# Order of the work in the last context-attention loop: scores first, projections in pairs and later, copies and residuals behind exponentials and maxima

**Profile.** One profiled execution on the slowest core, in us unless ns is written; L12 is line 12 of the kernel. 1 busy time (PEld: TensorE's weight loads), 2 busy tenths in 40 slices (PEclk: granted clock), 3 DMA queues, 4 the chain that ended last, 5 costly groups with the idle time before them and its releaser, 6 DMA issues.

```text
span 2515.0 us, 35672 instructions
## 1 busy us (share of the span) xinstructions
PE 2381.0 (95%) x13547; PEld 1710.8 (68%) x13556; DVE 1568.1 (62%) x2921; ACT 1313.9 (52%) x2253; POOL 898.1 (36%) x599
## 2 busy tenths in 40 slices
PE   8999998999999999999999999999899999998775
PEld 7555555855555588889899999999656565655542
DVE  5566664557667365877333333335788878886778
ACT  4556554255655434344444444444166666556677
POOL 3777777077677760200402202300140000031223
PEclk9999999999999999899999999999899999999887
DMA  2001001000100210000101101000333333420001
GB/s 82 13 13 26 13 13 47 14 13 13 26 13 9 76 56 13 30 6 1 51 18 35 34 1 43 10 1 1 95 79 82 90 87 85 96 61 21 1 1 34
DMA packets 55515, 88.12 MB, mean 35 GB/s; under 512 B 11944, under 2 KB 35888, under 8 KB 55344
## 3 DMA queue, kind: packets, MB, share of 16 engines
q1 hardware_dynamic: 55072, 85.70, 13.0%
q10 hardware_dynamic: 272, 0.13, 0.0%
HBM read 37.16 MB, written 2.10 MB: 16 GB/s over the span
## 4 chain that ended last, share of the span: by engine, by line
PE 82%; DVE 8%; ACT 6%; issue 2%; POOL 1%; DMA 1%; SPq 0%; another core or an unknown queue 0%; ACTq 0%; DVEq 0%; POOLq 0%
PE PS L85 81%; DVE s_nm L1775 2%; ACT a_P L608 2%; ACT a_QS L557 1%; POOL a_sum L780 1%; ACT x_E L2182 1%; DVE s_T L1748 0%; DVE x_sm L2261 0%; DVE x_rd L2236 0%; DVE s_Zd L1798 0%; DVE f_am L2453 0%; ACT f_Hq L2389 0%; DVE st_s L237 0%; DVE X L318 0%; PE PS L2073 0%
## 5 line engine op out<-in xcount | busy, mean ns | idle before, releaser
L780 POOL TENSOR_TENSOR a_sum<-a_sum,a_P 128x1024 f32<-128x1024 f32 x192 | 456.1, 2375 | 69.2 <-ACT a_P L608 45.4
L1296 DVE TENSOR_TENSOR m_gl<-m_g,m_gh 128x512 fp32r<-128x512 f32 x288 | 213.5, 741 | 419.0 <-ACT m_g L1161 419.0
L608 ACT ACTIVATE a_P<-PS 128x512 f32<-128x512 f32 x512 | 293.6, 600 | 278.2 <-PE PS L85 270.2
L1158 ACT ACTIVATE m_gh<-PS,cols 128x512 fp32r<-128x512 f32 x288 | 198.5, 689 | 447.4 <-PE PS L85 447.4
L655 DVE TENSOR_REDUCE a_nm<-PS 128x1 f32<-128x1024 f32 x256 | 301.5, 1216 | 131.3 <-PE PS L85 129.6
L1775 DVE TENSOR_REDUCE s_nm<-PS 128x1 f32<-128x512 f32 x512 | 331.0, 682 | 77.3 <-PE PS L85 74.6
L85 PE MATMUL PS<-m_w2h,m_gh 128*128 128x256 f32 x1152 | 322.2, 280 | 0.2 <-DVE X L1288 0.2
L85 PE MATMUL PS<-m_w2l,m_gh 128*128 128x256 f32 x1152 | 322.2, 280 | 0.0
L85 PE MATMUL PS<-m_w2h,m_gl 128*128 128x256 f32 x1152 | 322.0, 280 | 0.0
L1669 ACT ACTIVATE s_P<-PS 128x1024 f32<-128x1024 f32 x256 | 248.1, 1022 | 107.8 <-PE PS L85 107.4
L85 PE MATMUL PS<-a_P,a_V 128*64 128x512 f32 x1024 | 234.7, 600 | 5.0 <-ACT a_Z L581 5.0
(11 more groups left out here) (313 smaller groups left out, 4192.4 us busy)
## 6 DMA issues: line engine op xcount, KB each, us to landing
m_raw<-in_m_w SPq DMA_DIRECT2D x16, 1024.0 KB, 5.2
s_Q<-s_T SPq DMA_DIRECT2D x128, 128.0 KB, 2.4
s_K<-s_T SPq DMA_DIRECT2D x128, 128.0 KB, 2.4
a_KH<-a_KH SPq DMA_DIRECT2D x64, 128.0 KB, 2.4
a_wr<-in_w_qk SPq DMA_DIRECT2D x16, 256.0 KB, 2.9
X<-in_x SPq DMA_DIRECT2D x4, 512.0 KB, 6.2
a_P<-in_w_v SPq DMA_DIRECT2D x8, 256.0 KB, 5.8
m_raw<-in_c_w SPq DMA_DIRECT2D x2, 1024.0 KB, 10.6
```

The source lines that it names most:

```text
L608: e.activation(a_P[:, g % N_P, half * 512:half * 512 + 512], PS[:, s0 + half, :], ACT.Exp).then_inc(s["a_exp"], 1)
L780: e.tensor_tensor(o[:, :], a_P[:, (g - 1) % N_P, :] if k == 1 else o[:, :], a_P[:, g % N_P, :], ALU.add).then_inc(s["a_add"], 1)
L1158: e.activation(m_gh[r][:, :], PS[:, 4 + n % 3, :], func, bias=cols[:, bcol:bcol + 1]).then_inc(s["m_gh"], 1)
L1296: e.tensor_tensor(m_gl[r][:, :], m_g0[r][:, :], m_gh[r][:, :].bitcast(F32), ALU.subtract).then_inc(s["m_gl"], 1)
```

**Timings so far.**

| | before |
|---|---|
| median of 3 runs | 2515.51 us (2514.06 to 2516.83) |
| the profiled execution's own time | 2516.87 us |
| its span in the trace | 2515.0 us |
| mean granted TensorE clock | 0.975 of full speed |
| PE busy | 2381.0 us (95%) |
| DVE busy | 1568.1 us (62%) |
| ACT busy | 1313.9 us (52%) |
| POOL busy | 898.1 us (36%) |
| PE, 2420 to 2428 us of the span | 6.51 us of 8 |
| exponentials of the last loop, first and last start | 2300.9 and 2412.7 us |

**Computes.**

```python
D_MODEL, N_HEADS, D_K = 256, 16, 16                    # L1_xattn; q = x (2, 1024, 256), k = v = ctx (2, 64, 256)
qh = (q @ wq.T).reshape(bs, sq, N_HEADS, D_K).transpose(0, 2, 1, 3)
kh = (k @ wk.T).reshape(bs, sk, N_HEADS, D_K).transpose(0, 2, 1, 3)
vh = (v @ wv.T).reshape(bs, sk, N_HEADS, D_K).transpose(0, 2, 1, 3)
z = jnp.einsum('bhqd,bhkd->bhqk', qh, kh) / math.sqrt(D_K)
z = jnp.where(mask[:, None, :, :], jnp.float32(-10000000000.0), z)
z = jax.nn.softmax(z, axis=-1)
z = jnp.einsum('bhqk,bhkd->bhqd', z, vh)
z = z.transpose(0, 2, 1, 3).reshape(bs, sq, D_MODEL)
z = z @ wo.T

# the whole: two decoder layers, each self attention, context attention and a feed-forward part
x = _layernorm(x + L0_attn(x)); x = _layernorm(x + L0_xattn(x, ctx)); x = _layernorm(x + L0_ffn(x))
x = _layernorm(x + L1_attn(x)); x = _layernorm(x + L1_xattn(x, ctx, mask)); x = _layernorm(x + L1_ffn(x))

# L1_ffn: activations and weights rounded to integers in -128..127, by a scale from their greatest magnitude
xq = _act_fake_quant(x, clip_x[0])
h = _act_fake_quant(silu(xq @ quant(w_gate).T) * (xq @ quant(w_up).T), clip_down[0])
out = h @ quant(w_down).T
```

**Patch.** In each step TensorE makes the scores of tile `x` first, then the transposes of tile `x-4`, then weighing, projection and the rest. Projections of two tiles go into the two halves of one bank under one semaphore count, in steps 9, 11, 13, 14, 17, 18, 21 and 22 (before: one bank each, in steps 8, 10, ... 22). ScalarE's copies of the weighed values come behind the step's exponentials. VectorE's residual additions come behind the step's maxima, and its half of the query splitting ahead of the sums. The second query projection moves from step 9 to 10. The feed-forward weights are turned in nine pairs, in steps 14 to 22, where the last three use banks 4 and 5. Portions of the normalization start one step later.

```diff
...
-        for x in range(10, 20):
-            first = 3 * (x - 10) // 2 + x % 2
-            FT[x] = range(first, first + 2 - x % 2)
-        FT.update({19: [], 22: [14, 15], 23: [16, 17]})
-        QUERY = {7: 2, 9: 3}
+        for n, (x, bk) in enumerate(((14, 6), (15, 6), (15, 7), (18, 6), (19, 6), (19, 7), (20, 4), (21, 5), (22, 4))):
+            FT.setdefault(x, []).append((n, bk))
+        QUERY = {7: 2, 10: 3}
+        WEIGH = {4 * g + 8: g for g in range(4)}
+        PROJECT = {9: 0, 11: 1, 13: 2, 14: 3, 17: 4, 18: 5, 21: 6, 22: 7}
         XT = {20: [0, 1, 2, 3], 22: [4, 5], 23: [6, 7]}
-        o_free, last_on, n_zT, n_ft = {}, {}, 0, 0
+        o_free, last_on, n_zT, n_ft = {}, {4: ("x_ev", 2 * NT), 5: ("x_ev", 2 * NT)}, 0, 0
         for x in range(7, N_C):
-            if 0 <= x - 5 < NT and (x - 5) % 4 == 3:
+            if x in WEIGH:
                 for m in range(2):
                     n_zT += 1
-                    o_free["weigh", (x - 5) // 4, m], last_on[6 + m] = last_on[6 + m], ("x_zT", n_zT)
-            if 0 <= x - 7 < NT and (x - 7) % 2:
-                for i in (x - 8, x - 7):
-                    o_free["project", i], last_on[6 + i % 2] = last_on[6 + i % 2], ("x_res", i + 1)
+                    o_free["weigh", WEIGH[x], m], last_on[6 + m] = last_on[6 + m], ("x_zT", n_zT)
+            if x in PROJECT:
+                p = PROJECT[x]
+                o_free["project", p], last_on[6 + p % 2] = last_on[6 + p % 2], ("x_res", 2 * p + 2)
             if x in QUERY:
                 for m in range(2):
                     o_free["query", QUERY[x], m], last_on[6 + m] = last_on.get(6 + m), ("x_ql", 2 * QUERY[x] + m + 1)
-            for i, n in enumerate(FT.get(x, [])):
-                n_ft += 1
-                o_free["turned", n], last_on[6 + i % 2] = last_on[6 + i % 2], ("x_ft", n_ft)
+            for n, bk in FT.get(x, []):
+                n_ft += 2
+                o_free["turned", n], last_on[bk] = last_on[bk], ("x_ft", n_ft)
         def pe_l1x(e):
             def f_turned(n, bk):
-                i, r = divmod(n, 6)
-                w = IR[r]
-                if i < 2:
-                    e.wait_ge(s["f_qp"], 2 * n + 2)
-                else:
-                    e.wait_ge(s["f_qv"], 2)
-                for k in range(2):
+                for c in range(2):
+                    i, r = divmod(2 * n + c, 6)
+                    w, o = IR[r], c * 256
                     if i < 2:
-                        t = e.transpose(PS[:, bk, k * 128:k * 128 + w], f_w[i][0:w, r, k * 128:(k + 1) * 128],
-                                        ident[0:w, 0:w])
+                        e.wait_ge(s["f_qp"], 2 * (2 * n + c) + 2)
                     else:
-                        t = e.transpose(PS[0:w, bk, k * 128:(k + 1) * 128], f_w[2][:, k, r * 128:r * 128 + w], ident[:, :])
+                        e.wait_ge(s["f_qv"], 2)
+                    for k in range(2):
+                        if i < 2:
+                            t = e.transpose(PS[:, bk, o + k * 128:o + k * 128 + w], f_w[i][0:w, r, k * 128:(k + 1) * 128],
+                                            ident[0:w, 0:w])
+                        else:
+                            t = e.transpose(PS[0:w, bk, o + k * 128:o + (k + 1) * 128], f_w[2][:, k, r * 128:r * 128 + w],
+                                            ident[:, :])
                 t.then_inc(s["x_fp"], 1)
 
             for x in range(N_C):
-                j = x - 5
-                if 0 <= j < NT and j % 4 == 3:
-                    g = j // 4
-                    e.wait_ge(s["s_b7"], n_b7["vals", 1])
-                    e.wait_ge(s["x_ev"], 2 * j + 2)
-                    for m in range(2):
-                        who, v = o_free["weigh", g, m]
-                        e.wait_ge(s[who], v)
-                        for p in range(4):
-                            t = mm(e, PS[32 * p:32 * p + 32, 6 + m, :], x_V[g // 2][:, 4 * m + p, :],
-                                   x_PT[g % 2][:, 4 * m + p, :], True, True)
-                        t.then_inc(s["x_z"], 1)
-                j = x - 7
-                if 0 <= j < NT and j % 2:
-                    for i in (j - 1, j):
-                        if i == 1:
-                            e.wait_ge(s["x_lo"], 16)
-                        e.wait_ge(s["x_zT"], 2 * (i // 4) + 2)
-                        who, v = o_free["project", i]
-                        e.wait_ge(s[who], v)
-                        for k in range(2):
-                            t = mm(e, PS[:, 6 + i % 2, 0:256], x_zT[(i // 4) % 2][:, k, (i % 4) * 128:(i % 4 + 1) * 128],
-                                   x_raw["wo"][:, k, :], k == 0, k == 1)
-                        t.then_inc(s["x_o"], 1)
-                j = x - 4
-                if 0 <= j < NT:
-                    for p in range(8):
-                        if p % 4 == 0:
-                            e.wait_ge(s["x_n"], 2 * j + p // 4 + 1)
-                            if j:
-                                e.wait_ge(s["x_ev"], 2 * j - 1 + p // 4)
-                            else:
-                                e.wait_ge(s["s_exp"], N_K)
-                        t = e.transpose(PS[:, 4 + p // 4, (p % 4) * 128:(p % 4 + 1) * 128],
-                                        x_E[j % NE][:, p * 128:(p + 1) * 128], ident[:, :])
-                        if p % 4 == 3:
-                            t.then_inc(s["x_t"], 1)
                 j = x
                 if j < NT:
                     b, s0, cs = j // 8, 2 * (j % 2), slice(j * 128, j * 128 + 128)
@@ -2094,6 +2063,42 @@
                         mm3(e, PS[:, s0 + m, :], (xh[:, m, cs], xl[:, m, cs]), (x_Kh[b][m], x_Kl[b][m]), True, False)
                         t = mm(e, PS[:, s0 + m, :], x_mT[:, ms], x_neg[b], False, True)
                     t.then_inc(s["x_s"], 1)
+                j = x - 4
+                if 0 <= j < NT:
+                    for p in range(8):
+                        if p % 4 == 0:
+                            e.wait_ge(s["x_n"], 2 * j + p // 4 + 1)
+                            if j:
+                                e.wait_ge(s["x_ev"], 2 * j - 1 + p // 4)
+                            else:
+                                e.wait_ge(s["s_exp"], N_K)
+                        t = e.transpose(PS[:, 4 + p // 4, (p % 4) * 128:(p % 4 + 1) * 128],
+                                        x_E[j % NE][:, p * 128:(p + 1) * 128], ident[:, :])
+                        if p % 4 == 3:
+                            t.then_inc(s["x_t"], 1)
+                if x in WEIGH:
+                    g = WEIGH[x]
+                    e.wait_ge(s["s_b7"], n_b7["vals", 1])
+                    e.wait_ge(s["x_ev"], 8 * g + 8)
+                    for m in range(2):
+                        who, v = o_free["weigh", g, m]
+                        e.wait_ge(s[who], v)
+                        for p in range(4):
+                            t = mm(e, PS[32 * p:32 * p + 32, 6 + m, :], x_V[g // 2][:, 4 * m + p, :],
+                                   x_PT[g % 2][:, 4 * m + p, :], True, True)
+                        t.then_inc(s["x_z"], 1)
+                if x in PROJECT:
+                    p = PROJECT[x]
+                    if p == 0:
+                        e.wait_ge(s["x_lo"], 16)
+                    e.wait_ge(s["x_zT"], 2 * (p // 2) + 2)
+                    who, v = o_free["project", p]
+                    e.wait_ge(s[who], v)
+                    for i in (2 * p, 2 * p + 1):
+                        for k in range(2):
+                            t = mm(e, PS[:, 6 + p % 2, (i % 2) * 256:(i % 2) * 256 + 256],
+                                   x_zT[(i // 4) % 2][:, k, (i % 4) * 128:(i % 4 + 1) * 128], x_raw["wo"][:, k, :], k == 0, k == 1)
+                    t.then_inc(s["x_o"], 1)
                 if x in (2, 3):
                     for i in (2 * x - 4, 2 * x - 3):
                         e.wait_ge(s["s_zm"], 7 + i // 2)
@@ -2135,24 +2140,25 @@
                             t = e.transpose(PS[:, p % 3, k * 256 + (j % 2) * 128:k * 256 + (j % 2) * 128 + 128],
                                             X[:, j, k * 128:(k + 1) * 128], ident[:, :])
                     t.then_inc(s["f_xt"], 1)
-                for i, n in enumerate(FT.get(x, [])):
+                for n, bk in FT.get(x, []):
                     who, v = o_free["turned", n]
                     e.wait_ge(s[who], v)
-                    f_turned(n, 6 + i % 2)
+                    f_turned(n, bk)
 
         def act_l1x(e):
             done = Count(s["x_fp"])
 
             def f_turned(n, bk):
-                i, r = divmod(n, 6)
-                w = IR[r]
                 e.wait_ge(s["x_fp"], done.up())
-                if i < 2:
-                    dst = f_wT[i][:, :, r * 128:r * 128 + w]
-                    src = PS[:, bk, 0:256].rearrange("p (k n) -> p k n", k=2)[:, :, 0:w]
-                else:
-                    dst, src = f_dT[0:w, r, :], PS[0:w, bk, 0:256]
```

(56 more changed lines are left out.)

**After the run.** The kernel needs nearly the same time, 0.4% less.

The changed kernel took 2506.57 us (median of 5 runs, 2501.91 to 2507.34) against 2515.51 us before (median of 5 runs, 2512.86 to 2516.83). The ratio is 0.996, with a 95% interval of 0.995 to 0.9971: faster by 8.9 us.

A forecast was written before the change was run, and what follows sets the result against it. The prediction took a ring through TensorE, VectorE and ScalarE, no engine full, as the loop's bound. Gains of 7, about 2 and 1 us, less about 2 us, made 8 us less: 2507.5 us, range 2500 to 2514 us.

The forecast's parts named there:

- the prediction of 8 us less: Whole kernel: 2507.5 us, range 2500 to 2514 us; faster by over 0.2% given 0.76.
- The bound of the loop: Changed loop: no engine full; tiles follow at a TensorE, VectorE and ScalarE ring's pace, 6.8 us a tile before.
- What makes the scores early: Scores first in TensorE's order, no longer behind weighing and projection; VectorE had waited 10.3 us for scores.
- The pace of a tile: Tiles 8 to 15: 5.8 us a tile, so seven take 40.6 us instead of 47.7 us, 7 us off.
- a ring of 4.9 us: One loop step: scores 1.87 us, four transposes 0.63 us, a copy 0.65 us, second half of exponentials 1.75 us.
- The steps up to tile 8: Step 8: weighing and projection leave the way of the scores, giving about 2 us more.
- The end of the loop: Projections no longer waiting in a row gain 1 us; twelve feed-forward pieces from step 18 give back about 2 us.
- The way to the other side: TensorE waits at scores for exponentials and falls to half clock; slower by over 0.2% given 0.07.
- the forecast's sum for eight of them: Half of sixteen steps grow by 1.9 us each at half clock; minus the gains, the time would be 2522 us.
- The sum: Whole kernel: the gains and the give-back together make 8 us less, 2507.5 us.

The follow-up runs named there:

- the second trace of the change: The changed kernel, unaltered, run and profiled again in a later session: 2502.98 us, ratio 0.9957 against the kernel before.

**Why the prediction of 8 us less was met, and where its reasons were too short.**

The main cause: the change opens a ring of TensorE, VectorE and ScalarE, in which each tile's scores wait for earlier exponentials, and these for maxima and for TensorE's other work of the step. It takes two moves, both of them. In TensorE's order the scores and transposes now stand ahead of weighing and projection, and in ScalarE's order the copies of the weighed values stand behind the exponentials. With the whole change, the kernel took 2506.57 us instead of 2515.51 us, and the loop in the trace 124.1 us instead of 138.6 us. With TensorE's old order put back alone it took 2515.40 us, with ScalarE's copies put back alone 2515.68 us, and with TensorE's new order in the old kernel 2512.32 us (ratio 0.9993, interval 0.9984 to 1.0003). Neither move without the other is worth anything that the runs can tell. That the two are enough is not shown: no run puts the projections, which the change also pairs and moves to later steps than the weighing, back to where they were.

**The bound of the loop: right in part.** The prediction said that no engine was full there, and that tiles followed at the pace of a ring in which weighing and projection stood ahead of scores and transposes. After the change ScalarE's wait for transposes went from 12.5 to 5.3 us, and VectorE's for scores from 10.3 to 4.5 us. TensorE had stood 8.3 us at weighing and projection until ScalarE's copies of feed-forward pieces freed their bank, and that wait is gone. But of the 47.7 us from tile 8 to tile 15, the chain of waits before already lay on VectorE for 21.5 us, on TensorE for 11.6 and on ScalarE for 9.7 us; of the 38.0 us after it, 27.4, 3.8 and 4.8 us (the rest is on no engine in the profile). What the change took off the chain is on TensorE and ScalarE, and VectorE's own work was the largest share from the start.

**What makes the scores early: the step that failed.** The prediction summed a ring with "the scores first" and gave the gain to TensorE's order; of copies and residuals it said only that TensorE's work needs them. The order alone gave nothing measurable. An engine that still does a copy at the head of its step makes the whole step wait for a producer that has just been moved back: ScalarE's wait for the weighed values grew from 6.3 to 13.8 us, its exponentials came later, and the next scores wait for those. The copies' place is the second move that the gain needs. The residuals' place is not, in the changed kernel, where each projection comes a step or more after its weighing: with the residuals alone put back it took 2504.89 us. In the old kernel with the new order, where weighing and projection share step 8, VectorE stood 8.4 us at the residuals of step 8 with the maxima of tile 8 behind them. How much of the loss in that kernel is the copies' and how much the residuals' stays open.

**The pace of a tile: a little too slow.** It allowed 5.8 us, from a ring of 4.9 us and hand-overs; from tile 8 to tile 15 the trace shows 5.4 us a tile, and the seven tiles gave 9.7 us where 7 us were forecast. In the middle of the loop the end of the ring is now VectorE, busy for 23.7 of 25 us, with the maxima between the small steps of a normalization. The prediction had named these steps as what keeps the pace above 4.9 us. From 2358.8 to 2388.1 us the chain of waits is on no other engine.

**The steps up to tile 8: the size about right, by luck.** The gain there is 3.3 us in the trace (tile 8 starts 59.3 us after the first exponential before, and 56.0 us after it now), with 2 us forecast for step 8 because weighing and projection leave the way of the scores. TensorE's order is not what gives it: with the old order put back alone tile 8 still starts after 55.5 us, and with ScalarE's copies put back alone after 59.3 us. What this part needs is the copies' place. Both of these kernels also have the projection moved out of step 8, and what that move gives no run shows.

**The end of the loop: wrong in sign.** The prediction gained 1 us from the projections and gave back 2 us for twelve feed-forward pieces behind step 17 instead of six. From tile 15 to the first scaling of the last part the traces show 31.5 us before and 30.2 us after, a gain of 1.4 us. The late pieces cost nothing that the runs can tell: with seven of the nine pairs in steps 11 to 17 the kernel took 2503.27 us beside 2502.98 us of the change in the same session. ScalarE had stood 4.8 us idle at that place before, waiting for transposes; whether the later copies fill that gap no run shows. With TensorE's new order in the old kernel this end took only 27.1 us, 3 us less than in the change. With the pieces early in the changed kernel it took 31.4 us, so their lateness is not the reason; what is stays open.

**The way to the other side: it came before tile 8, and cost little there.** The fear was that TensorE would stand at the scores' wait and fall to its lower clock. In the changed kernel it did so before tile 8: it stood idle for 2.77 and then 4.09 us at scores that waited for exponentials, and the eight score matmuls behind the second wait took 3.81 us at a granted clock of 0.50. In the kernel before, the same tile's scores took 3.72 us at 0.53, behind waits of 1.97 and 1.03 us for ScalarE's copies. Tiles 2 to 5 start 0.5 to 0.9 us later than before, and tile 6 already 0.5 us earlier. From 2345 to 2420 us the granted clock was 1.00 (0.84 before in the last 25 us of that stretch; 0.95 there in the second trace of the change), and TensorE's wait for exponentials is at most 1.0 us. With ScalarE's copies put back it came behind tile 8 too: idle for 4.58 us, then scores at 3.80 us instead of 1.87 us. The price of such a fall was sized rightly at 1.9 us a time; only the forecast's sum for eight of them is 2522.7 us by its own terms and not 2522 us. The Trainium skill, TensorE: Matmul & The Clock Gate, section "HAM oscillation — how this bites in real kernels", tells of a matmul loop in which the DMA wait between two bursts lets the clock fall, so that the next burst starts slow; this trace agrees for a wait on another engine, with 4.58 us of idle time and 3.80 us for the scores behind it. The same page, section "Step-by-step: what each phase is for", says that matmuls stay in program order and only loads of weights are pulled ahead; the traces agree: in step 10 of the kernel before the projection waited 3.07 us, and the transposes and scores of that step came only behind it.

**The sum.** The forecast of 2507.5 us lies 0.9 us from the measured 2506.57 us, and this is luck: it is closer than its parts deserve. In the traces the loop is shorter by 14.4 us, not by 8 us: 3.3 us up to tile 8, 9.7 us to tile 15, and 1.4 us at the end. The profiled executions of the change were its shortest in both sessions (2501.91 and 2498.57 us, medians 2506.57 and 2502.98 us). What a middle execution spends more, 4.4 to 4.7 us, is in no trace, so where it lies stays open. In the second session the medians of the kernel before and of the change lay 12.5 us apart (2515.43 and 2502.98 us), further than the 8.9 us of the first.

**What to carry to other kernels.**

When work moves back in the order of one engine, look up who consumes it, and where in its own order that consumer waits: a wait at the head of a step holds up all that stands behind it, and the gain of the first move can vanish whole. Test such a change by undoing each move alone, since two necessary moves look like one cause as long as only one of them is tried, and add the moves alone to the old kernel as well, since undoing shows what is needed and not what is enough. A copy out of PSUM that nobody needs in this step belongs behind the work that the ring waits for.

**What the runs showed of the hardware.**

A wait in this loop can be paid twice on TensorE: with ScalarE's copies put back to the head of the step, after 4.58 us of idle time the eight matmuls of a tile's scores took 3.80 us instead of 1.87 us. So a schedule that merely closes gaps can also gain from the clock: from 2345 to 2420 us it was granted at 1.00 in the changed kernel, where the three 25 us stretches before had 0.98, 0.97 and 0.84.

VectorE's small steps depend on what GpSimd does. In the changed kernel a 128x4 multiplication with two inputs in SBUF took 0.90 us while GpSimd multiplied, and 0.16 us just afterwards:

```profile
2378.35 2.06 POOL L2307 TENSOR_TENSOR x_E<-x_E,x_rd 128x512 f32<-128x512 f32 x2 [3.02 <-DVE x_rd L2254]
2378.53 0.90 DVE L263 TENSOR_TENSOR st_r<-st_r 128x4 f32<-128x4 f32 x1
2379.46 0.96 DVE L267 TENSOR_TENSOR st_r<-st_r 128x4 f32<-128x4 f32 x1
2380.46 0.16 DVE L271 SCALAR_TENSOR_TENSOR st_r<-st_r 128x4 f32<-128x4 f32 x1
2380.65 0.16 DVE L263 TENSOR_TENSOR st_r<-st_r 128x4 f32<-128x4 f32 x1
```

The Trainium skill, SBUF — State Buffer, section "Who interferes with whom", says that a VectorE instruction with two SBUF inputs contends with a GpSimd instruction that reads SBUF. The trace agrees: the second slow step ends at 2380.42 us and GpSimd's pair of multiplications at 2380.41 us, and the two slow steps put some 1.5 us on VectorE's chain there. The kernel before has the same (0.90 and 0.97 us from 2383.36 us on), so this is no part of the gain.
